# An eleventh receptance before the experts, its result in the place of a recurrent matrix

## The chip, the core and the metric

One core of one Trainium2 chip runs the whole program. The engines are TensorE (PE, matrix products; PEld is its loading of weights), VectorE (DVE), ScalarE (ACT), GpSimd (POOL) and SyncE (SP), whose queue issues most DMA transfers. The metric is device time in microseconds; of several runs the median is given. Less is better.

## What is computed

128 sequences of 64 steps with 256 values each go through four layers. Each layer's result is added to the running x.

```python
x = x + L0(cond, x)        # a gated recurrence: r, z sigmoids, candidate tanh
x = x + L1(x, ids, cond)   # 16 experts, chosen by a hash of the token, times a receptance
x = x + L2(cond, x)        # a recurrence with one gate
x = x + L3(x, cond)        # a plain tanh recurrence
```

The change is about the receptance of the second layer. Here is its core, cut:

```python
xprev = concatenate([shift_state[:, None, :], x[:, :-1]], axis=1)
xk = x + (xprev - x) * time_maa_k      # goes to the experts
xr = x + (xprev - x) * time_maa_r
...
y = out_pad[slot].reshape(B, T, D)     # the experts' rows, back in place
r = sigmoid(einsum('btd,ed->bte', xr, w_recept))
return r * y
```

So for each step of time a receptance r can be computed as soon as the first layer has given x at this step and at the one before. It is needed only when y is there.

## The kernel before

Values lie with the 256 features in two halves on the 128 partitions, and the 128 sequences beside one another. Two steps of time make a **pair**; there are 32 pairs, n = 0 to 31. A product with a weight matrix that isn't part of a recurrence is done for a pair at a time, with each operand split into a high part in a reduced format and a low rest: three products high*high, high*low, low*high for each of 2 x 2 blocks, 12 matrix instructions 128x128 by 128x256 (`prod_split`, L472). The products inside the recurrences are full f32, eight instructions 128x128 for two halves (`prod32`, L451).

The program has three stages, written one after the other for each engine. The order on each engine is the order in which its code is written; semaphores tie the engines together.

1. **The first scan** (`pair_a`): the gated recurrence over 64 steps t. ScalarE makes the sigmoids and the tanh, VectorE the product r*h (L1317), (z-1)*h (L1320), z*candidate (L1329) and the new h (L1334), and the mixed rows xk of the step before (`mix`, L1202). POOL adds h to x (`step_a`, L1588) and scatters the rows xk to their experts' places in DRAM (L1597). For the last three steps TensorE turns xk (`turn_rows`, L509), ScalarE writes it out as rows (L779) and POOL scatters it. When all is scattered, SP loads the rows of expert 0 (`load_rows`, L355).
2. **The experts**: for each of 16 experts its rows are transposed, split, multiplied with the key matrix (`hidden`, L596), squared, and multiplied with the value matrix (`project`, L610). Expert 0's rows are transposed on TensorE (`turn_first`, L585) and then split by ScalarE (`split_in`, L940) and VectorE (`low_in`).
3. **The second scan** (`pair_c`): layers 2 and 3, pair by pair, staggered, with the gather of the experts' rows y (L1634), their transposes (`turn_y`, L642), and r*y (`gate_y`, L1463).

A **receptance** n needs on VectorE a difference of x (`early_delta`, L1245), a mix (`early_mix`, L1254) and a low half (`early_low`, L1161); on ScalarE a copy that rounds to the high half (`early_high`, L815) and the sigmoid of the product (`early_sig`, L806); on TensorE the 12 products. The tables `xr_slot` and `xrs_of` say where its operand lies, `rr_of` where its result lies until y comes.

Three constants set when the receptances are done. `EARLY` = 10: receptances 0 to 9 are done at the end of the first scan, where rows are on their way to DRAM and back. On VectorE their differences and mixes are put into spare room in the scan: those of receptance n at steps 19 + 4n and 21 + 4n.

```python
if MIX <= t < MIX + 4 * EARLY and (t - MIX) % 4 == 0:
    early_delta((t - MIX) // 4)
if MIX <= t < MIX + 4 * EARLY and (t - MIX) % 4 == 2:
    early_mix((t - MIX) // 4)
```

On TensorE, receptances 0 to 4 lie between the products of the last two steps, 5 to 8 behind them, and the last one behind the transposes of expert 0:

```python
for n in range(5, EARLY - 1):
    early_rec(n)
turn_first()
early_rec(EARLY - 1)
pe.wait_ge(rec_sig, EARLY - 1)
experts(0)
```

`BRIDGE` = 15 and `RA` = 16: receptances 10 to 15 and 16 are done between the experts and the second scan (`first_pair`), and from there each pair n of the second scan does receptance n + `RA`, as long as there is one: pairs 1 to 15. `over_pairs` writes out the first pairs up to `EARLY` - 3, runs the next in a loop of two pairs, and so on. In a pair without a receptance the two transposes of y stand apart, `turn_y` with s = 1 coming later.

Of the kernel before, what the change touches and what calls it, by code (L numbers as in the profile page):

```python
# [39 lines left out]
P = 128  # L40
B, T, D = 128, 64, 256
K = D // P
W = K * B
NP = T // 2
E, F = 16, 512
# [8 lines left out]
U_R, U_Z, U_H, L2_H, L3_H = range(5)  # L54
# [1 line left out]
HI, LO = 0, 1  # L56
AHEAD = 4
HELD = 4
EARLY = 10
RA = 16  # L60
BRIDGE = 15
SLOTS = 11
PLACE = 5
SPLIT = 13
# [6 lines left out]
def wait_past(eng, sem, count):  # L71

    if not isinstance(count, int) or count > 0:
        eng.wait_ge(sem, count)
# [7 lines left out]
def build(nc, x, cond, ids, cmats, mats, smats, vecs, w_key, w_value, out, turned, rows, yrows):  # L82
    with ExitStack() as ctx:
        scope = [ctx]

        def sb(name, shape, dt=F32):
            return scope[0].enter_context(nc.sbuf_tensor(name, shape, dt))
# [11 lines left out]
        wm = sb("wm", [P, 5, K, D])  # L99
# [2 lines left out]
            scope[0] = early  # L102
            wr_g = sb("wr_g", [P, 3, 2, K, D], F32R)
        scope[0] = ctx
        rr_more = sb("rr_more", [P, EARLY - HELD, 2 * W])
        vec = sb("vec", [P, NVEC, K])
        ident = sb("ident", [P, P])
        slot_i = sb("slot_i", [P, T], I32)
# [5 lines left out]
        xrs = [sb("xrs", [P, 2, 2, K, B], F32R)]  # L114
# [7 lines left out]
        with ExitStack() as phase:  # L122
# [6 lines left out]
            eidx = sb("eidx", [P, E, T])  # L129
# [37 lines left out]
        with ExitStack() as phase:  # L167
# [4 lines left out]
            x2s = sb("x2s", [P, 2, 2, K, B], F32R)  # L172
            x3s = sb("x3s", [P, 2, 2, K, B], F32R)
            rr_on = sb("rr_on", [P, (NP - EARLY) * 2 * W])
            yrow = sb("yrow", [P, 4, D])
# [94 lines left out]
        def split_of(tile):  # L270

            return lambda c, k: tile[:, c, :, k, :]
# [2 lines left out]

        wx = wm[:, U_R, :, :]

        def parity(q):

            return (q + RA) % 2  # L280

        def wr_of(m):

# [2 lines left out]
        def rr_of(n):  # L286

            if isinstance(n, int) and n < HELD:
                return rr[:, n, :]
            if isinstance(n, int) and n < EARLY:  # L290
                return rr_more[:, n - HELD, :]
            return rr_on[:, bass.ds((n - EARLY) * 2 * W, 2 * W)]

        def xr_slot(n):

            if n >= EARLY:
                return (xr[0], dx2[0], xr[0], xr[1], dx2[1])[n - EARLY][:, :]
            if n < 6:
                return wsrc[:, n, :, :].rearrange("p k d -> p (k d)")
            if n < 8:  # L300
                return (xr[0], dx2[0])[n - 6][:, :]
            return onehot[:, (n - 8) * E // 2:(n - 7) * E // 2, :].rearrange("p e t -> p (e t)")

        def xrs_of(n):

            if n >= EARLY:
                return {EARLY + 2: x2s, EARLY + 3: x3s}.get(n, xrs[n % 2])
            return xrs[0] if n % 3 == 0 else xsp[:, n % 3 - 1, :, :, :, :]

        def over_pairs(eng, pair_c, first=1):  # L310

            for n in range(first, EARLY - 2):
                pair_c(n, n % 2, n // 2, True)
            full = (NP - RA - 1) // 2
            with eng.Fori(EARLY // 2 - 1, full) as i:
                pair_c(2 * i, 0, i, True)
                pair_c(2 * i + 1, 1, i, True)
            for n in range(2 * full, 2 * full + 2):
                pair_c(n, n % 2, n // 2, True)
            with eng.Fori(full + 1, NP // 2 - 2) as i:  # L320
                pair_c(2 * i, 0, i, False)
                pair_c(2 * i + 1, 1, i, False)
            for n in range(NP - AHEAD, NP + 2):
                pair_c(n, n % 2, n // 2, True)
# [114 lines left out]
        def _(pe):  # L439
# [15 lines left out]
            def receptance(n, halves, bk):  # L455

                pe.wait_ge(xr_lo, n + 1)
                wait_past(pe, rec_sig, n - 1)
                prod_split(bk, S_REC, split_of(halves)).then_inc(rec_mm, 1)
# [140 lines left out]
            def project(e, u, last=False):  # L600

                pe.wait_ge(value_lo, e + 1)
                wait_past(pe, o_ready, (e - 1) * 2)
                if isinstance(e, int) and e == 1:
                    pe.wait_ge(rec_sig, EARLY)
                for f in range(FT):
                    pe.wait_ge(hid_lo, e * FT + f + 1)
                    for s in range(ST):
                        for a, b in ((HI, HI), (HI, LO), (LO, HI)):
                            mm = pe.matmul(OB[2 * u + s // 2][:, (s % 2) * D:(s % 2 + 1) * D],  # L610
                                           hidr[:, a, f, s * P:(s + 1) * P], wvr[:, u, b, f, :],
                                           start=f == 0 and s % 2 == 0 and (a, b) == (HI, HI),
                                           stop=f == FT - 1 and a == LO, skip_group_check=True)
                        if last and f == FT - 1 and s == 1:
                            mm.then_inc(o_half, 1)
                mm.then_inc(o_mm, 1)
# [17 lines left out]
            G, Q, REC, Y = bank[0:2], bank[2:4], bank[4:6], bank[6:8]  # L634
# [29 lines left out]
            def single2(s):  # L664

                pe.wait_ge((x2_first, x2_ready)[s], 1)
                return prod32(step_of((G[0], Q[0])[s], s), wz,
                              lambda k: xs[:, s * W + W + k * B:s * W + W + (k + 1) * B], start=True)

            def first_pair():  # L670
                for n in range(EARLY, BRIDGE):
                    receptance(n, xrs_of(n), REC[n % 2])
                pe.wait_ge(o_ready, E * 2)
                turn_y(0, 0, 0, 1)
                receptance(BRIDGE, xrs_of(BRIDGE), REC[BRIDGE % 2])
                pe.wait_ge(wz_in, 16)
                single2(0)
                turn_y(0, 0, 1, 1, bank[3:4])
                step2(0, 0, 0)
                single2(1).then_inc(x2_used, 1)  # L680
                for s in range(2):
                    turn_y(1, 1, s, 1)
                step2(1, 0, 1, Q)
                receptance(RA, xrs_of(RA), REC[RA % 2])
                for s in range(2):
                    turn_y(2, 0, s, 2)
                proj2(1, 1)
# [18 lines left out]
            def pair_c(n, q, i, ahead):  # L706
                if isinstance(n, int) and n >= NP - 1:
                    if n == NP - 1:
                        last_pair(2 * n, q)
                    return  # L710
                full = ahead and exists(n + RA)

# [18 lines left out]
                if exists(n + 3) and not full:  # L731
                    turn_y(n + 3, 1 - q, 1, i + 2 + q)
                if ahead and exists(n + RA, start=RA):
                    receptance(n + RA, xrs[parity(q)], REC[parity(q)])
                if exists(n - 1):
# [8 lines left out]
        def _(act):  # L744
# [58 lines left out]
            def receptance(n, bk):  # L803
                own_wait()
                act.wait_ge(rec_mm, n + 1)
                act.activation(rr_of(n).rearrange("p (s k b) -> p k s b", s=2, k=K), pair_of(bk), ACT.Sigmoid)\  # L806
                   .then_inc(rec_sig, 1)
# [193 lines left out]
            G, Q, REC = bank[0:2], bank[2:4], bank[4:6]  # L1001
            receptance(EARLY, REC[0])
            high_on(EARLY + 4, EARLY + 1)
            receptance(EARLY + 1, REC[1])
            high_xr(BRIDGE, 0, 1, 4)
            for n in range(EARLY + 2, BRIDGE):
                receptance(n, REC[n % 2])
            high_xr(RA, 1, 0, 2)
            receptance(BRIDGE, REC[BRIDGE % 2])

            def flat(t, c):
                return t[:, c, :, :, :].rearrange("p s k b -> p (s k b)")
# [73 lines left out]
            state2(0, 0)  # L1086
            high_x2(1)
            gate2(1, 0, 1, Q)
            receptance(RA, REC[RA % 2])
            state2(1, 1)  # L1090
            high_x2(2)
            over_pairs(act, pair_c)
# [3 lines left out]
        def _(dve):  # L1096
# [126 lines left out]
            def mix_r(n, p, bufs):  # L1223

                dve.wait_ge(dx2_ready, n + 1)
                wait_past(dve, xr_lo, n + 1 - bufs)
                xr3, dx3 = (v[p][:, :].rearrange("p (s k b) -> p s k b", s=2, k=K) for v in (xr, dx2))
                x3 = xs[:, pair(n)].rearrange("p (s k b) -> p s k b", s=2, k=K)
                for k in range(K):
                    a = dve.scalar_tensor_tensor(xr3[:, :, k, :], dx3[:, :, k, :], vec[:, V_MR, k:k + 1],  # L1230
                                                 x3[:, :, k, :], ALU.mult, ALU.add)
                a.then_inc(xr_ready, 1)

            def deltas(n, p):
                dve.tensor_tensor(dx2[p][:, :], xs[:, pair(n, before=1)], xs[:, pair(n)], ALU.subtract)\
                   .then_inc(dx2_ready, 1)
# [21 lines left out]
            def early_low(n):  # L1258

                dve.wait_ge(xr_hi, n + 1)  # L1260
                f = [xrs_of(n)[:, c, :, :, :].rearrange("p s k b -> p (s k b)") for c in (HI, LO)]
                low(f[LO], xr_slot(n), f[HI], xr_lo)
# [87 lines left out]
            t = T - 1  # L1350
# [9 lines left out]
            early_low(6)  # L1360
            early_low(7)
            low_value(0, 0)
            early_low(8)
            early_low(9)
            dve.wait_ge(x1_ready, T)


# [78 lines left out]
            early_mix(EARLY + 4)  # L1446
            deltas(BRIDGE, 0)
            mix_r(BRIDGE, 0, 3)
# [84 lines left out]
                    .then_inc((x2_first, x2_ready)[s], 1)  # L1533

            def ahead_xr(n):
                deltas(n + 1, n % 2)
                mix_r(n + 1, n % 2, 2)

            dve.wait_ge(xr_lo, BRIDGE)
            ahead_xr(BRIDGE)  # L1540
# [167 lines left out]
```

## Time and profile before

| | |
|---|---|
| median of 3 runs | 776.45 us (776.2 to 778.74) |
| the profiled execution's own time | 776.96 us |
| its span, first to last instruction | 775.2 us |
| granted TensorE clock, mean over the span | 0.998 |
| TensorE busy | 763.2 us, 98% |
| VectorE / ScalarE / GpSimd busy | 620.7 / 500.0 / 227.7 us |

The profile is of one execution. Busy time is the time in which an engine had an instruction in work. The idle time of an engine costs something only where another waits for it, so the table is read together with the waits and with the chain of work that ended last, which is followed back from the last instruction. In a timeline neighbouring instructions of one kind are merged into a row; the number behind the start is the length of the row, and where an engine stood idle in front of it, that time and what ended it stand in brackets. The ends of TensorE's instructions are modelled, so consecutive rows overlap by some 0.15 us; the chain counts each from the end of the one before.

### The profile page before, as it was taken

The page shows a single profiled execution, that of the slowest core. Times are in us where ns is not written, and L with a number is a line of the kernel's source. Part 1 is how long each engine was busy: PE and PEld are TensorE (multiplying, and loading weights), DVE is VectorE, ACT ScalarE, POOL GpSimd, SP SyncE. Part 2 cuts the span into 40 slices and gives each one's busy share as a digit, 9 for nine tenths or more (in the row PEclk, how much of TensorE's full clock was granted, in tenths as well). Part 3 has the DMA queues.
Part 4 walks back from the last instruction along what each step waited for, and adds up shares of the span by engine and source line. Part 5 has one row for each costly group of instructions (what it writes and reads, how often), then busy time and mean ns, then how long its engine had stood idle before and what let it go on. Part 6 is the DMA issues. An engine that isn't in the chain of part 4 may idle for free.

```text
span 775.2 us, 18588 instructions
## 1 busy us (share of the span) xinstructions
PE 763.2 (98%) x6182; PEld 743.8 (96%) x6182; DVE 620.7 (80%) x1439; ACT 500.0 (64%) x1196; POOL 227.7 (29%) x233
## 2 busy tenths in 40 slices
PE   9999999999999999999999999999999999999997
PEld 8999999999999999989999999998999999999996
DVE  5788777777777777869899999988888887777773
ACT  6455655555555555767777777765766766666664
POOL 2112664333333333400000000025344344444411
PEclk9999999999999999999999999999999999999999
DMA  9956665463333333266665675323345445455543
GB/s 329 339 128 175 178 192 143 123 190 86 82 82 82 81 82 82 66 174 191 203 182 170 192 214 165 107 74 104 83 87 113 87 87 113 99 112 119 122 82 68
DMA packets 119060, 104.44 MB, mean 135 GB/s; under 512 B 72675, under 2 KB 97770, under 8 KB 118883
## 3 DMA queue, kind: packets, MB, share of 16 engines
q1 hardware_dynamic: 107970, 78.32, 34.9%
q0 software_dynamic: 10608, 24.77, 15.1%
q10 hardware_dynamic: 432, 0.79, 0.3%
q8 instruction: 19, 0.31, 0.2%
q14 instruction: 31, 0.25, 0.1%
HBM read 54.30 MB, written 49.68 MB: 134 GB/s over the span
## 4 chain that ended last, share of the span: by engine, by line
PE 92%; DVE 3%; DMA 2%; ACT 1%; issue 1%; SPq 0%; ACTq 0%; DVEq 0%; POOLq 0%
PE bank L451 36%; PE bank L472 31%; PE bank L610 12%; PE bank L596 11%; PE bank L642 2%; DMA wsrc<-smats 1%; DMA ein<-rows 1%; DMA yrow<-yrows,slot_i 0%; DMA rows<-ein,slot_i 0%; DMA yrows<-yo 0%; DVE xs L1475 0%; DVE wr_g L1161 0%; DVE rr L1463 0%; DVE pos L1149 0%; DVE bank L1185 0%
## 5 line engine op out<-in xcount | busy, mean ns | idle before, releaser
L451 PE MATMUL bank<-h,wm 128*128 128x128 f32 x2032 | 248.7, 276 | 0.5 <-ACT h L1035 0.4
L451 PEld LDWEIGHTS bank<-h,wm 128*128 128x128 f32 x2032 | 237.5, 192 | 1.4 <-ACT h L1035 0.8
L472 PE MATMUL bank<-xsp,wr_g 128*128 128x256 f32 x1152 | 166.6, 289 | 0.3 <-DVE wr_g L1161 0.2
L472 PEld LDWEIGHTS bank<-xsp,wr_g 128*128 128x128 f32 x1152 | 144.2, 189 | 0.8 <-DVE wr_g L1161 0.4
L1634 POOL DMA_INDIRECT yrow<-yrows,slot_i x64 | 72.1, 1127 | 212.0 <-DMA yrows<-yo 191.5
L1588 POOL TENSOR_TENSOR xs<-xs,h 128x256 f32<-128x256 f32 x63 | 45.5, 723 | 185.7 <-DVE h L1334 177.2
L610 PEld LDWEIGHTS bank<-wvr,hidr 128*128 128x128 f32 x768 | 94.3, 192 | 1.2
L610 PE MATMUL bank<-wvr,hidr 128*128 128x256 f32 x768 | 94.7, 283 | 0.0
L596 PE MATMUL bank<-einr,wkr 128*128 128x512 f32 x384 | 90.1, 391 | 0.0
L596 PEld LDWEIGHTS bank<-einr,wkr 128*128 128x128 f32 x384 | 71.1, 188 | 14.0
L1597 POOL DMA_INDIRECT rows<-ein,slot_i x64 | 75.8, 1185 | 14.3 <-issue 11.5
L871 ACT ACTIVATE rg<-bank 128x256 f32<-128x256 f32 x63 | 24.1, 383 | 78.3 <-PE bank L451 78.0
L451 PE MATMUL bank<-rg,wm 128*128 128x128 f32 x504 | 66.9, 276 | 0.8 <-DVE rg L1317 0.7
L1643 POOL DMA_DIRECT2D out<-h x31 | 30.1, 973 | 127.1 <-ACT h L1041 114.9
L1481 DVE TENSOR_TENSOR gz<-g,xs 128x128 f32<-128x128 f32 x128 | 33.9, 290 | 37.8 <-ACT g L1029 37.8
L451 PEld LDWEIGHTS bank<-rg,wm 128*128 128x128 f32 x504 | 61.5, 191 | 1.3 <-DVE rg L1317 1.2
L1395 DVE TENSOR_TENSOR hsq<-hrel 128x512 f32<-128x512 f32 x64 | 44.2, 692 | 16.5 <-ACT hrel L958 13.1
L472 PE MATMUL bank<-x2s,wr 128*128 128x256 f32 x384 | 53.1, 287 | 0.7 <-DVE x2s L1161 0.7
L472 PE MATMUL bank<-x3s,wr 128*128 128x256 f32 x384 | 53.0, 287 | 0.1
L958 ACT ACTIVATE hrel<-bank 128x512 f32<-128x512 f32 x64 | 38.3, 599 | 22.9 <-PE bank L596 22.1
L1041 ACT ACTIVATE h<-bank,vec 128x128 f32<-128x128 f32 x128 | 40.0, 367 | 19.2 <-PE bank L451 19.2
L1029 ACT ACTIVATE g<-bank,vec 128x128 f32<-128x128 f32 x128 | 40.0, 363 | 19.1 <-PE bank L451 17.9
(155 smaller groups left out, 1246.8 us busy)
## 6 DMA issues: line engine op xcount, KB each, us to landing
rows<-zeros SPq DMA_DIRECT2D x4, 2048.0 KB
wkv<-w_key SPq DMA_DIRECT2D x16, 512.0 KB, 4.2
wkv<-w_value SPq DMA_DIRECT2D x16, 512.0 KB, 5.0
out<-xs SPq DMA_DIRECT2D x31, 256.0 KB, 3.0
out<-h POOLq DMA_DIRECT2D x31, 256.0 KB, 4.1
turned<-quad SPq DMA_DIRECT2D x244, 32.0 KB, 1.8
ein<-turned SPq DMA_DIRECT2D x61, 128.0 KB, 2.1
ein<-rows SPq DMA_DIRECT2D x60, 128.0 KB, 2.8
```

Of the source, the lines that this page charges most:

```text
L451: mm = pe.matmul(dst(o), w[:, k, o * P:(o + 1) * P], rhs(k), start=start and o == 0 and k == 0, stop=k == K - 1, skip_group_check=True)
L472: mm = pe.matmul(pair_of(bk)[:, o, :, :], wr_of(m)[:, m % 3, a, k, o * P:(o + 1) * P], rhs(b, k), start=not seeds and (o, k, a, b) == (0, ...
L596: mm = pe.matmul(HB[f % 2][:, :], wkr[:, u, a, k, f * P:(f + 1) * P], einr[:, b, k, :], start=k == 0 and (a, b) == (HI, HI), stop=k == K - ...
L610: mm = pe.matmul(OB[2 * u + s // 2][:, (s % 2) * D:(s % 2 + 1) * D], hidr[:, a, f, s * P:(s + 1) * P], wvr[:, u, b, f, :], start=f == 0 an ...
L958: act.activation(hrel[:, f % 2, :], HB[f % 2][:, :], ACT.Relu).then_inc(rel_ready, 1)
L1029: act.activation(g2[:, half(k)], pair_of(banks[q])[:, k, s, :], ACT.Sigmoid, bias=vec[:, V_B2, k:k + 1]).then_inc(g_sig, 1)
L1041: a = act.activation(h3[:, 2 * q + s, half(k)], pair_of(banks[q])[:, k, s, :], ACT.Tanh, bias=vec[:, V_B3, k:k + 1])
L1395: dve.tensor_tensor(hsq[:, f % 2, :], hrel[:, f % 2, :], hrel[:, f % 2, :], ALU.mult)\
L1481: dve.tensor_tensor(gz[:, half(k)], g2[:, half(k)], xs[:, bass.ds(t * W + W + k * B, B)], ALU.mult)\
L1588: pool.tensor_tensor(xs[:, at(t)], xs[:, at(t)], h[:, 1 - u, :], ALU.add).then_inc(x1_ready, 1)
L1597: pool.indirect_dma_start(rows, bass.IndirectOffsetOnAxis(slot_i[:, t:t + 1], axis=0), row[:, u, :], None, bounds_check=last_slot, oob_is_ ...
L1634: pool.indirect_dma_start(yrow[:, u, :], None, yrows, bass.IndirectOffsetOnAxis(slot_i[:, t:t + 1], axis=0), bounds_check=zero_row, oob_is ...
```

## The change

Eleven receptances instead of ten are done at the end of the first scan. The result of the eleventh, number 10, is kept where the candidate's recurrent matrix U lies, `wm[:, U_H]`, which the first scan has used for the last time by then; its operand is built in `eidx`, a table of the routing that is dead by then. `rr_more` keeps its size under a new constant, `PACKED`. `BRIDGE` and `RA` grow by one with `EARLY`, so all later receptances are done one pair earlier, and pair 15 of the second scan has none. `n % 2`, which chose between two buffers or banks, is replaced by a count from the first receptance behind the experts. `over_pairs` writes out two more pairs ahead of its first loop, which shrinks by two. The first expert's second product now waits for all eleven sigmoids, since receptance 10 uses one of its banks. The diff, with `n % 2` replaced by `alternate(n)` in six further places left out:

```diff
-EARLY = 10
-RA = 16
-BRIDGE = 15
+PACKED = 10
+EARLY = 11
+RA = 17
+BRIDGE = 16
...
-        rr_more = sb("rr_more", [P, EARLY - HELD, 2 * W])
+        rr_more = sb("rr_more", [P, PACKED - HELD, 2 * W])
...
+        def alternate(n):
+
+            return (n - EARLY) % 2
+
         def parity(q):
 
-            return (q + RA) % 2
+            return alternate(q + RA)
...
             if isinstance(n, int) and n < HELD:
                 return rr[:, n, :]
+            if isinstance(n, int) and n < PACKED:
+                return rr_more[:, n - HELD, :]
             if isinstance(n, int) and n < EARLY:
-                return rr_more[:, n - HELD, :]
+                return wm[:, U_H, :, :].rearrange("p k d -> p (k d)")
             return rr_on[:, bass.ds((n - EARLY) * 2 * W, 2 * W)]
...
+            if n == PACKED:
+                return eidx[:, 0:E // 2, :].rearrange("p e t -> p (e t)")
             return onehot[:, (n - 8) * E // 2:(n - 7) * E // 2, :].rearrange("p e t -> p (e t)")
...
-            for n in range(first, EARLY - 2):
+            even = EARLY + EARLY % 2
+            for n in range(first, even - 2):
                 pair_c(n, n % 2, n // 2, True)
             full = (NP - RA - 1) // 2
-            with eng.Fori(EARLY // 2 - 1, full) as i:
+            with eng.Fori(even // 2 - 1, full) as i:
...
-                if isinstance(e, int) and e == 1:
+                if isinstance(e, int) and e < 2:
                     pe.wait_ge(rec_sig, EARLY)
...
             low_value(0, 0)
-            early_low(8)
-            early_low(9)
+            for n in range(8, EARLY):
+                early_low(n)
             dve.wait_ge(x1_ready, T)
```

**TensorE between the two stages.** The first rows are the end of the first scan's receptances; `ident,ein` are the transposes of expert 0, and the products with `einr` and `hidr` are expert 0 itself. Receptance n reads `xrs` where n is a multiple of three and `xsp` else. Before:

```order
L472 MATMUL bank<-xrs,wr 128x256 x12
L472 MATMUL bank<-xsp,wr 128x256 x24
L585 MATMUL bank<-ident,ein 128x128 x8
L472 MATMUL bank<-xrs,wr 128x256 x12
L596 MATMUL bank<-einr,wkr 128x512 x24
L610 MATMUL bank<-wvr,hidr 128x256 x48
```

and after the change:

```order
L482 MATMUL bank<-xrs,wr 128x256 x12
L482 MATMUL bank<-xsp,wr 128x256 x24
L482 MATMUL bank<-xrs,wr 128x256 x12
L595 MATMUL bank<-ident,ein 128x128 x8
L482 MATMUL bank<-xsp,wr 128x256 x12
L606 MATMUL bank<-einr,wkr 128x512 x24
L620 MATMUL bank<-wvr,hidr 128x256 x48
```

Receptance 9 (`xrs`) now stands ahead of the transposes, and receptance 10 (`xsp`) in the place that it had.

**VectorE at step 61 of the first scan.** `h` and `quad` end the step; `xsp<-wsrc` is the low half of receptance 1, `wkr` the low half of expert 0's key matrix; `rg<-rg,h` is r*h of step 62, and `xk` the mixed rows of step 61. Before:

```order
L1334 TENSOR_TENSOR h<-hh,wh 128x128 x2
L1209 STREAM_TRANSPOSE quad<-xk 128x256
L1161 TENSOR_TENSOR xsp<-wsrc,xsp 128x512
L1161 TENSOR_TENSOR wkr<-wkv,wkr 128x1024
L1317 TENSOR_TENSOR rg<-rg,h 128x128 x2
L1320 SCALAR_TENSOR_TENSOR wh<-zg,h 128x256
L1202 SCALAR_TENSOR_TENSOR xk<-xs,stay,dx 128x128 x2
```

and after the change:

```order
L1344 TENSOR_TENSOR h<-hh,wh 128x128 x2
L1219 STREAM_TRANSPOSE quad<-xk 128x256
L1264 SCALAR_TENSOR_TENSOR eidx<-eidx,vec,xs 128x2x128 x2
L1171 TENSOR_TENSOR xsp<-wsrc,xsp 128x512
L1171 TENSOR_TENSOR wkr<-wkv,wkr 128x1024
L1327 TENSOR_TENSOR rg<-rg,h 128x128 x2
L1330 SCALAR_TENSOR_TENSOR wh<-zg,h 128x256
L1212 SCALAR_TENSOR_TENSOR xk<-xs,stay,dx 128x128 x2
```

The mix of receptance 10 (`eidx`) has come in ahead of two low halves and of r*h.

**ScalarE between the two stages.** Copies to `xsp` and `xrs` are high halves, `rr_more` and `wm` take sigmoids, `einr` is the split of expert 0's rows. Before:

```order
L815 ACTIVATE xrs<-onehot 128x512
L806 ACTIVATE rr_more<-bank 128x2x2x128 x3
L940 ACTIVATE einr<-bank 128x512 x2
L806 ACTIVATE rr_more<-bank 128x2x2x128
```

and after the change:

```order
L825 ACTIVATE xrs<-onehot 128x512
L816 ACTIVATE rr_more<-bank 128x2x2x128
L825 ACTIVATE xsp<-eidx 128x512
L816 ACTIVATE rr_more<-bank 128x2x2x128 x3
L950 ACTIVATE einr<-bank 128x512 x2
L816 ACTIVATE wm<-bank 128x2x2x128
```

One high half and one sigmoid more stand ahead of the split.

## Rows read from the trace of the kernel before

**Rows 1.** The page, its first lines: span, then busy time by engine.
```profile
span 775.2 us, 18588 instructions
PE 763.2 (98%) x6182; PEld 743.8 (96%) x6182; DVE 620.7 (80%) x1439; ACT 500.0 (64%) x1196; POOL 227.7 (29%) x233
```

**Rows 2.** The waits of TensorE: us in total, times, longest; the longest group.
```profile
PE bank L585 <- DMA ein<-rows: 1.9, 1, 1.9
```

**Rows 3.** The chain that ended last, between the stages: start us, us, what.
```profile
325.34 2.41 DMA rows<-ein,slot_i
...
327.84 4.12 DMA ein<-rows
...
333.10 1.41 PE bank L472 x12
```

**Rows 4.** Timeline of all engines between the stages: start us, us, what.
```profile
328.08 0.69 DVE L1161 TENSOR_TENSOR xrs<-onehot,xrs 128x512 fp32r<-128x512 f32 x1
...
328.82 0.60 ACT L806 ACTIVATE rr_more<-bank 128x512 f32<-128x512 f32 x1 [0.29 <-PE bank L472]
...
332.01 1.09 PE L585 MATMUL bank<-ident,ein 128*128 128x128 f32 x8 [1.87 <-DMA ein<-rows]
332.76 1.09 ACT L940 ACTIVATE einr<-bank 128x512 fp32r<-128x512 f32 x2 [1.93 <-PE bank L585]
...
334.35 5.65 PE L596 MATMUL bank<-einr,wkr 128*128 128x512 f32 x24
```

**Rows 5.** The chain in the second scan: pairs 7 and 8, then 16 and 17.
```profile
585.46 1.79 PE bank L451 x16
587.25 2.83 PE bank L472 x24
...
593.72 1.79 PE bank L451 x16
...
659.58 1.79 PE bank L451 x16
661.37 1.42 PE bank L472 x12
...
666.43 1.79 PE bank L451 x16
```

**Rows 6.** Timeline of VectorE in the first scan, steps 53 to 62.
```profile
274.28 0.49 DVE L1317 TENSOR_TENSOR rg<-rg,h 128x128 f32<-128x128 f32 x2 [0.46 <-ACT rg L871]
...
282.32 1.08 DVE L1245 TENSOR_TENSOR onehot<-xs 128x512 f32<-128x512 f32 x1
...
291.93 1.21 DVE L1254 SCALAR_TENSOR_TENSOR onehot<-onehot,vec,xs 128x256 f32<-128x256 f32 x2
...
302.86 0.49 DVE L1317 TENSOR_TENSOR rg<-rg,h 128x128 f32<-128x128 f32 x2 [1.25 <-ACT rg L871]
...
317.98 0.69 DVE L1161 TENSOR_TENSOR xrs<-wsrc,xrs 128x512 fp32r<-128x512 f32 x1
```

**Rows 7.** Timeline of VectorE at the end of step 61.
```profile
311.14 1.09 DVE L1161 TENSOR_TENSOR xsp<-wsrc,xsp 128x512 fp32r<-128x512 f32 x1
312.16 1.21 DVE L1161 TENSOR_TENSOR wkr<-wkv,wkr 128x1024 fp32r<-128x1024 f32 x1
313.29 0.48 DVE L1317 TENSOR_TENSOR rg<-rg,h 128x128 f32<-128x128 f32 x2
...
314.03 0.60 DVE L1202 SCALAR_TENSOR_TENSOR xk<-xs,stay,dx 128x128 f32<-128x128 f32 x2
```

**Rows 8.** Timeline of POOL at the end of step 61.
```profile
310.95 0.73 POOL L1588 TENSOR_TENSOR xs<-xs,h 128x256 f32<-128x256 f32 x1 [2.66 <-DVE h L1334]
```

**Rows 9.** Timeline of TensorE behind r*h at steps 54 and 62.
```profile
275.54 1.90 PE L472 MATMUL bank<-xsp,wr_g 128*128 128x256 f32 x14
...
314.98 0.38 PE L509 MATMUL bank<-ident,xk 128*128 128x128 f32 x2
```

More of the change, by code:

```diff
@@ L306, in xrs_of @@
             if n >= EARLY:
-                return {EARLY + 2: x2s, EARLY + 3: x3s}.get(n, xrs[n % 2])
+                return {EARLY + 2: x2s, EARLY + 3: x3s}.get(n, xrs[alternate(n)])
             return xrs[0] if n % 3 == 0 else xsp[:, n % 3 - 1, :, :, :, :]
         def over_pairs(eng, pair_c, first=1):
-            for n in range(first, EARLY - 2):
+            even = EARLY + EARLY % 2
+            for n in range(first, even - 2):
                 pair_c(n, n % 2, n // 2, True)
             full = (NP - RA - 1) // 2
-            with eng.Fori(EARLY // 2 - 1, full) as i:
+            with eng.Fori(even // 2 - 1, full) as i:
                 pair_c(2 * i, 0, i, True)
@@ L671, in first_pair @@
                 for n in range(EARLY, BRIDGE):
-                    receptance(n, xrs_of(n), REC[n % 2])
+                    receptance(n, xrs_of(n), REC[alternate(n)])
                 pe.wait_ge(o_ready, E * 2)
                 turn_y(0, 0, 0, 1)
-                receptance(BRIDGE, xrs_of(BRIDGE), REC[BRIDGE % 2])
+                receptance(BRIDGE, xrs_of(BRIDGE), REC[alternate(BRIDGE)])
                 pe.wait_ge(wz_in, 16)
@@ L683, in first_pair @@
                 step2(1, 0, 1, Q)
-                receptance(RA, xrs_of(RA), REC[RA % 2])
+                receptance(RA, xrs_of(RA), REC[alternate(RA)])
                 for s in range(2):
@@ L1006, in _ @@
             for n in range(EARLY + 2, BRIDGE):
-                receptance(n, REC[n % 2])
+                receptance(n, REC[alternate(n)])
             high_xr(RA, 1, 0, 2)
-            receptance(BRIDGE, REC[BRIDGE % 2])
+            receptance(BRIDGE, REC[alternate(BRIDGE)])
             def flat(t, c):
@@ L1088, in _ @@
             gate2(1, 0, 1, Q)
-            receptance(RA, REC[RA % 2])
+            receptance(RA, REC[alternate(RA)])
             state2(1, 1)
@@ L1535, in ahead_xr @@
             def ahead_xr(n):
-                deltas(n + 1, n % 2)
-                mix_r(n + 1, n % 2, 2)
+                deltas(n + 1, alternate(n))
+                mix_r(n + 1, alternate(n), 2)
             dve.wait_ge(xr_lo, BRIDGE)
```

## The prediction

> **What bounds the kernel now.** I read the busy shares first: TensorE is busy 763.2 of 775.2 us, 98% [rows 1]. So only two things can shorten the kernel: less work on TensorE, or work put where it now stands idle. The receptance is computed for 32 pairs before and after, so the change can only do the second. Next I read who TensorE waited for. One wait is larger than the others in the middle of the run: 1.9 us on the load of the first expert's rows [rows 2].
>
> The chain of waits and the timeline show how that wait comes about. The last row goes to DRAM in 2.41 us, the load of the rows of expert 0 takes 4.12 us [rows 3], and TensorE has only receptances 5 to 8 to do meanwhile. It runs out of them at 332.01 - 1.87 = 330.14 and starts the eight transposes of expert 0 at 332.01 [rows 4]. Receptance 9 comes behind the transposes and takes 1.41 us on the chain [rows 3]. Between the two scans TensorE has no further gap that the change touches.
>
> The last view is the chain in the last stage. A pair of steps that also computes a receptance has a period of 593.72 - 585.46 = 8.26 us, one that doesn't has 666.43 - 659.58 = 6.85 us [rows 5]. The group that holds the projection and the receptance lasts 2.83 us, the projection alone 1.42 us [rows 5]. Both give 1.41 us for a receptance, and TensorE has no idle time in either kind of pair: there the receptance is paid in full.
>
> **The change, part by part.**
>
> *The receptance that leaves the last stage.* Pairs 1 to 15 of the loop carried receptances 17 to 31; now pairs 1 to 14 carry 18 to 31. Pair 15 becomes one of the shorter kind: **-1.41 us**. Its transposes of y are only put in two halves, as in pairs 16 and later. The copy, the subtractions, the mix and the sigmoid of that receptance lay beside TensorE's work, so their going gives nothing. The receptances between the experts and the scan are again seven (now 11 to 17), with the same buffers and banks, since the alternation is counted from the first of them: 0. Two more pairs of the loop are written out, and one round of the loop goes. Pair 7 was the last written-out one and pair 8 the first of the loop, and the step between them is the 8.26 us above: 0.
>
> *The receptance that comes in front.* Receptance 9 now stands ahead of the transposes and receptance 10 behind them. Behind the transposes nothing changes, 12 products for 12. Ahead of them the 1.41 us fall into 1.87 us of idle time, and 0.46 us of it stay. Receptance 9 is ready to go there: its low half is done at 328.08 + 0.69 = 328.77 [rows 4], before 330.14. Receptance 10 needs the buffer that receptance 7 read. ScalarE's sigmoid of receptance 7 began on its product at 328.82 [rows 4]; the new copy takes that place (about 0.6 us), the low half another 0.69 us, so the operand is there at about 330.1, and TensorE wants it after the transposes, at 333.1 by the chain [rows 3]. ScalarE has one more sigmoid ahead of its split of the transposed rows: receptance 9 would end at 330.14 + 1.41 = 331.55, its sigmoid takes 0.60, and the split starts at 332.76 [rows 4]: 0.6 us to spare. If this cover went, up to 1.41 us would come back. The new wait of the first expert's second product on sigmoid 10 is behind ScalarE's work for the first product, which it must do after that sigmoid anyway: 0. The queues of SP and POOL issue the same instructions in the same order.
>
> *What VectorE does for it.* This is the term that costs. The difference of receptance 10 comes at step 59, in front of the product r*h of step 60. VectorE stood idle for 1.25 us there [rows 6], and a difference takes 1.08 us [rows 6]: 0. The mix comes at step 61, and there is no idle time: the low half of receptance 1 (311.14), the low half of a key matrix (312.16) and r*h of step 62 (313.29) follow one another without a gap [rows 7]. A mix takes 1.21 us [rows 6] and, as 313.29 - 312.16 = 1.13 for an operation of 1.21 shows, the next starts 0.08 before its end: 1.13 us. In exchange the low half of receptance 1 moves away from the addition that POOL starts at 310.95 and ends at 311.68 [rows 8]. Beside that addition it took 1.09 us; such an operation without it took 0.69 us [rows 6, 7]. So it advances the queue by 0.61 instead of 1.02 us, and r*h starts at 311.14 + 1.13 + 0.61 + 1.13 = 314.01, which is 0.72 us later. The other end, where it stays at 1.02, is 1.13 us later.
>
> What of this reaches TensorE? Where r*h was late once, it started at 274.28 and TensorE was through with its product and went on at 275.54, 1.26 us later [rows 6, 9]. At step 62 TensorE went on at 314.98, that is 1.69 us after 313.29 [rows 7, 9]: 0.43 us of slack, so 0.72 becomes 0.29. But what TensorE does next is the transpose of the mixed rows xk of step 61, which VectorE makes right behind: 314.03 + 0.60 becomes 315.35 [rows 7], against 314.98 now: 0.37 and a few hundredths for the hand-over. I take **+0.4 us**; with the long end, 1.13, it is 0.8; with none of it reaching TensorE, 0. A gain is excluded, as VectorE only has more to do ahead of r*h. No wait of TensorE stands from there to the transposes of step 63, which release the last row, so the delay passes through the rows' way to DRAM and back, and shifts both ends of the 1.87 us alike.
>
> The Trainium skill has a rule on this pair of engines (SBUF — State Buffer, Who interferes with whom): a VectorE instruction with two inputs in SBUF and a GpSimd instruction that reads SBUF exclude each other, and the later one waits until the first is through. The trace agrees in kind, but by the rule the low half would have lost 311.68 - 311.14 = 0.54 us, and it lost 0.40. If the mix paid the rule's 0.14 us more, the time would be 775.6 instead of 775.4.
>
> *Sum.* -1.41 + 0 + 0.4 = **-1.0 us** on the profiled execution's own 776.96 us (its span is 775.2), which makes 775.95. That execution lies 0.51 us above the median of the runs, 776.45; from the median the forecast is **775.4 us**, 0.13% below it. About 0.3%, or 2.3 us, is what a measurement of this kernel can tell from no change; the one receptance that the change moves is 1.41 us at most.
>
> **The rivals.**
>
> *The mix costs TensorE nothing.* Then the whole receptance is gained: 776.45 - 1.41 = 775.0. For it: TensorE has 0.43 us of slack to r*h, and the xk of step 61 was ready before it was wanted. Against it: both cushions together are smaller than 0.72 us.
>
> *VectorE stays slow beside POOL.* If the low half of receptance 1 remains at 1.09 us, POOL's work merely sliding along, the delay is 0.8 us and the time 776.45 - 1.41 + 0.8 = 775.8. Against it: POOL's addition is over at 311.68, before the mix is.
>
> *Receptance 10 holds TensorE up (slower).* It stands in TensorE's order between the transposes and the first expert, and waits for VectorE's low half, which waits for ScalarE's copy. Both queues are long there. By the rows it has 333.1 - 330.1 = 3.0 us to spare; beyond that each microsecond late is one lost, and from 4.0 us late the kernel is slower than before. A copy pushed behind two further sigmoids of waiting receptances, 2 x 1.41, and one split of the rows, 1.09 [rows 4], is 3.9 us late; a low half that comes one of its own lengths later still, 4.6 us, makes 776.45 - 1.0 + 1.6 = 777.0. Against it: the written order has the copy ahead of these sigmoids.
>
> *The bubble isn't filled.* If the row load came 1.41 us sooner or receptance 9 started only behind the transposes, the 1.41 us are merely moved, and with the 0.4 us of the mix the time is 776.9. Against it: nothing in the load's chain moves earlier.
>
> **How the numbers follow.** Chances: the forecast 0.66, the mix free 0.14, VectorE slow 0.12, receptance 10 late 0.04, bubble unfilled 0.04. All of these lie between 774.1 and 778.8, so within 0.3% of the median; what is left for either sign is the spread of the runs, one of which stood at 778.74: faster 0.04, same 0.92, slower 0.04. The range takes in the free mix, 775.0, and the slow VectorE, 775.8, and some tenths of spread on each side: 774.7 to 776.5.
>
> **What would show it.** In the changed profile the wait of the transposes on the row load should be about 0.4 to 0.5 us instead of 1.9; the first expert's first product should start some 0.4 us later than 334.35 [rows 4]; r*h of step 62 should start 0.7 us later, with a pause of TensorE before the transposes of step 61; pair 15 should be 1.41 us shorter. I am wrong if the transposes start over 1 us later, if TensorE waits for a low half in front of receptance 10, or if a pair of the last stage has another period than 8.26 or 6.85 us.

## The result and the profile after

The changed kernel takes **775.35 us** in the median of 12 executions (775.16 to 776.15); the kernel before takes 778.28 in 12 executions beside it (776.2 to 778.9). The ratio on record is 0.9975 with a 95% interval of 0.9967 to 0.9984: faster by 0.25%, some 1.9 us. The medians alone stand 2.9 us apart, because the executions of before fall into two groups, five at 776.2 to 777.3 us and seven at 778.1 to 778.9, and their median lies in the upper one. The forecast was 775.4 us, 1.0 us below the 776.45 known then. So the time was met, but the gain over the kernel before is about twice the 1.0 us of the sum: of the three executions known at the forecast only one was long. Where the second microsecond comes from is the main question below.

The page of the profiled execution after (775.56 us) and the waits of TensorE, the line of the row load:

```profile
span 773.8 us, 18503 instructions
PE 762.8 (99%) x6182; PEld 742.6 (96%) x6182; DVE 621.2 (80%) x1439; ACT 500.4 (65%) x1196; POOL 228.7 (30%) x233
```

```profile
PE bank L595 <- DMA ein<-rows: 0.5, 1, 0.5
```

TensorE does the same 6182 products. The wait of 1.9 us [rows 2] is 0.5 us. The timeline after, from step 61 to expert 0 (start, length, engine, what):

```profile
309.87 0.50 DVE L1344 TENSOR_TENSOR h<-hh,wh 128x128 f32<-128x128 f32 x2
...
310.64 1.22 DVE L1264 SCALAR_TENSOR_TENSOR eidx<-eidx,vec,xs 128x256 f32<-128x256 f32 x2
...
311.78 0.68 DVE L1171 TENSOR_TENSOR xsp<-wsrc,xsp 128x512 fp32r<-128x512 f32 x1
...
312.38 1.21 DVE L1171 TENSOR_TENSOR wkr<-wkv,wkr 128x1024 fp32r<-128x1024 f32 x1
...
313.52 0.48 DVE L1327 TENSOR_TENSOR rg<-rg,h 128x128 f32<-128x128 f32 x2
...
314.92 0.44 PE L519 MATMUL bank<-ident,xk 128*128 128x128 f32 x2
...
329.44 0.69 DVE L1171 TENSOR_TENSOR xsp<-eidx,xsp 128x512 fp32r<-128x512 f32 x1 [0.72 <-ACT xsp L825]
...
329.93 1.57 PE L482 MATMUL bank<-xrs,wr 128*128 128x256 f32 x12
...
331.60 0.60 ACT L816 ACTIVATE rr_more<-bank 128x512 f32<-128x512 f32 x1 [0.82 <-PE bank L482]
...
332.01 1.09 PE L595 MATMUL bank<-ident,ein 128*128 128x128 f32 x8 [0.51 <-DMA ein<-rows]
...
332.76 1.09 ACT L950 ACTIVATE einr<-bank 128x512 fp32r<-128x512 f32 x2 [0.56 <-PE bank L595]
...
334.35 5.68 PE L606 MATMUL bank<-einr,wkr 128*128 128x512 f32 x24
```

and of before the one row that these have to be counted from, the new h at the end of step 61:

```profile
310.37 0.49 DVE L1334 TENSOR_TENSOR h<-hh,wh 128x128 f32<-128x128 f32 x2
```

The absolute times deceive: in both executions the first product of expert 0 starts at 334.35 [rows 4]. But the execution after came to this h half a microsecond earlier; what lies ahead of it was that much shorter. That is no work of the change: the changed kernel came to it at 310.17 in another execution (run 6), and the kernel before at 310.11 (run 1). Counted from the h of step 61, r*h of step 62 starts at 3.65 us instead of 2.92 [rows 7], the transposes of xk at 5.05 instead of 4.61 [rows 9], and expert 0 at 24.48 instead of 23.98. Receptance 9 (329.93) lies in the former gap, and its sigmoid (331.60) is done before the split (332.76).

The chain in the second scan after; pair 15 starts at 651.28, and its group of 12 products at 653.06 is without the receptance:

```profile
643.24 1.79 PE bank L461 x16
645.02 2.83 PE bank L482 x24
...
651.28 1.79 PE bank L461 x16
653.06 1.42 PE bank L482 x12
...
654.70 1.79 PE bank L461 x16
...
658.12 1.79 PE bank L461 x16
```

Pair 15 now takes 658.12 - 651.28 = 6.84 us. The pair in front of it takes 8.04 us, which is neither of the two periods in the prediction. But before has the same 8.04 us in its last pair with a receptance, from here to the 659.58 of [rows 5], so the change did not make it:

```profile
651.54 1.79 PE bank L451 x16
```

The end of the chain, the last addition to x, before and after:

```profile
770.52 0.42 DVE xs L1559
```

```profile
769.01 0.43 DVE xs L1569
```

From the start of expert 0 to there it is 436.17 us before and 434.66 after: 1.51 us less, 1.41 of it the receptance. So up to there the two profiled executions differ by -0.50 (their start), +0.50 (VectorE at step 61) and -1.51 us. Without the start that is the sum of the prediction, and it explains 1.0 us, not 1.9.

### The profile page after: what moved, and what is told of

Same layout as the page of the kernel before. It is cut to its first block, busy times and chain, and to the rows that moved or that the text cites. A ratio compares the mean times of both kernels' runs of the same rounds, so it can differ in the third digit from the quotient of the medians.

```text
span 773.8 us, 18503 instructions
## 1 busy us (share of the span) xinstructions
PE 762.8 (99%) x6182; PEld 742.6 (96%) x6182; DVE 621.2 (80%) x1439; ACT 500.4 (65%) x1196; POOL 228.7 (30%) x233
## 4 chain that ended last, share of the span: by engine, by line
PE 92%; DVE 4%; DMA 2%; ACT 1%; issue 1%; SPq 0%; ACTq 0%; DVEq 0%; POOLq 0%
PE bank L461 36%; PE bank L482 31%; PE bank L620 12%; PE bank L606 11%; PE bank L652 2%; DMA wsrc<-smats 1%; DMA ein<-rows 1%; DMA yrow<-yrows,slot_i 0%; DMA rows<-ein,slot_i 0%; DMA yrows<-yo 0%; DVE xs L1485 0%; DVE wr_g L1171 0%; DVE rr L1473 0%; DVE pos L1159 0%; DVE bank L1195 0%
```

## The experiments

**1. The kernel before against itself.** No edit.

> The kernel before, unchanged, against itself. The runs of before lay between 776.2 and 778.9, those of the changed kernel between 775.2 and 776.2, so the ratio of 0.9975 says some 2 us where the sum of the prediction says 1.0. Theory (the sum is whole, the rest is the spread of before): a ratio that holds 1.000, with both halves spread over the same 776.2 to 778.9; a run in the upper part should be longer in a place that the change doesn't touch, at the start above all. Rival (the upper part of the spread belongs to the wait on the row load, which the change has filled): the longer runs show a longer wait there or a lower clock behind it, over 2 us in all.

777.11 us in the median (775.96 to 778.68), ratio to the other executions of before 0.9993 (0.9983 to 1.0002). The profiled execution was a long one, 778.00 us, and shows why. Stretches of it (us, then busy time of PE, PEld, DVE, ACT, POOL, then the granted clock of TensorE as a share of 2.4 GHz, DMA share, GB/s):

```profile
326.00:332.00 6.00, 4.08 (x36) 3.88 (x35) 2.44 (x4) 3.11 (x6) 0.04 (x1) 1.00 0.53 186
332.00:334.00 2.00, 2.00 (x16) 2.00 (x15) 0.83 (x2) 1.09 (x2) 0.00 (x0) 0.72 0.11 38
334.00:336.00 2.00, 2.00 (x9) 1.80 (x9) 0.46 (x1) 0.67 (x2) 0.00 (x0) 0.50 1.05 209
336.00:338.00 2.00, 2.00 (x10) 1.61 (x9) 1.09 (x1) 1.48 (x2) 0.00 (x0) 0.93 1.09 235
```

The same stretch of the profile on which the prediction rests:

```profile
334.00:336.00 2.00, 2.00 (x13) 1.71 (x12) 0.75 (x2) 1.39 (x2) 0.00 (x0) 1.00 0.90 195
```

TensorE waited 1.92 us for the row load, and behind it its clock fell from 2.4 to 1.2 GHz (0.50). The means of 0.72, 0.50 and 0.93 over three stretches of 2 us amount to 1.1 + 2.0 + 0.3 = 3.4 us at half clock. Its timeline, and the store of the last experts' rows in the chain, of this execution and of the profile of before:

```profile
310.11 0.50 DVE L1334 TENSOR_TENSOR h<-hh,wh 128x128 f32<-128x128 f32 x2
...
331.72 1.09 PE L585 MATMUL bank<-ident,ein 128*128 128x128 f32 x8 [1.92 <-DMA ein<-rows]
...
335.03 6.22 PE L596 MATMUL bank<-einr,wkr 128*128 128x512 f32 x24
```

```profile
515.97 2.20 DMA yrows<-yo
```

```profile
514.72 2.18 DMA yrows<-yo
```

From the h of step 61 to the store it is 205.86 us here and 204.35 in the profile of before. The transposes start equally late in both, 21.61 and 21.64 us behind that h, so the difference lies behind them: the half clock costs **1.5 us**. The rival holds in kind, a lower clock behind the wait, but the price is 1.5 us and not the "over 2" that it named. The theory's guess, the start, gives a smaller spread: over the profiled executions of this study the h of step 61 comes between 309.63 and 310.51, and the two profiles with the half clock (310.11 here, 310.39 in run 4) lie within that.

**2. Without VectorE's delay.**

```diff
                 if t == T - 3:
                     early_low(1)
-                    low_key(0, 0)
...
             for n in range(8, EARLY):
                 early_low(n)
+            low_key(0, 0)
```

> The changed kernel, with the low half of expert 0's key matrix moved on VectorE from step 61 to behind the low halves of the receptances, where VectorE waits anyway. Theory (the mix of step 61 delays r*h of step 62 and by it TensorE by 0.43 us): r*h of step 62 starts at least 0.4 us earlier against its own step than in the changed kernel, TensorE's products of step 62 and the transposes of xk have no pause, and the time is 0.4 us under the changed kernel's, about 774.9; the wait on the row load stays at 0.5 us. Rival (the mix was free, the half microsecond is chance): no change, 775.3.

775.38 us in 6 executions (774.90 to 775.63), ratio to before 0.9967 (0.9956 to 0.9979). That is not the 774.9 expected but the rival's 775.3. The changed kernel wasn't run beside it, though, so the time alone doesn't decide. The trace does: r*h of step 62 starts 312.86 - 310.35 = 2.51 us behind the h of step 61 instead of 3.65, expert 0 starts 334.32 - 310.35 = 23.97 us behind it, as before the change, and the wait is 0.51 us. Run 7 repeats it beside the changed kernel.

**3. Receptance 9 back behind the transposes.**

```diff
-            for n in range(5, EARLY - 1):
+            for n in range(5, EARLY - 2):
                 early_rec(n)
             turn_first()
+            early_rec(EARLY - 2)
             early_rec(EARLY - 1)
-            pe.wait_ge(rec_sig, EARLY - 1)
+            pe.wait_ge(rec_sig, EARLY - 2)
...
-            for n in range(EARLY - 4, EARLY - 1):
+            for n in range(EARLY - 4, EARLY - 2):
                 early_sig(n)
...
             split_in(0)
+            early_sig(EARLY - 2)
             early_sig(EARLY - 1)
```

> The changed kernel, but receptance 9 stays behind the transposes of expert 0, with receptance 10 behind it, and their two sigmoids behind the split. Theory (the idle time ahead of the transposes is what pays for the receptance): the wait on the row load is 1.9 us again, the first product of expert 0 starts 1.4 us later than in the changed kernel, and the time is 775.35 + 1.4 = 776.8. Rival (the receptance is gained elsewhere, or its place doesn't matter): within 0.3 us of the changed kernel.

```profile
309.63 0.49 DVE L1346 TENSOR_TENSOR h<-hh,wh 128x128 f32<-128x128 f32 x2
...
331.75 1.09 PE L595 MATMUL bank<-ident,ein 128*128 128x128 f32 x8 [1.89 <-DMA ein<-rows]
...
335.50 5.61 PE L606 MATMUL bank<-einr,wkr 128*128 128x512 f32 x24
```

The wait is back at 1.89 us, and expert 0 starts at 25.87 us, 1.39 us later than in the changed kernel. The seven executions with a mean clock of 0.998 or more have a median of 776.78, as expected; but five of the twelve have 0.995 to 0.997 and take 778.8 to 779.4, so the median of all is 777.54, ratio 1.0004 (0.9993 to 1.0015). With the gap the long executions came back too.

**4. Only VectorE's part, in the kernel before.**

```diff
+                if t == T - 5:
+                    dve.tensor_tensor(extra, xs[:, pair(EARLY, before=1)], xs[:, pair(EARLY)], ALU.subtract)\
+                       .then_inc(extra_ready, 1)
+                if t == T - 3:
+                    dve.wait_ge(extra_ready, 1)
...
+                    for k in range(K):
+                        a = dve.scalar_tensor_tensor(e3[:, :, k, :], e3[:, :, k, :], vec[:, V_MR, k:k + 1],
+                                                     x3[:, :, k, :], ALU.mult, ALU.add)
```

> The kernel before, with nothing but the difference at step 59 and the mix at step 61 of an eleventh receptance added on VectorE, the result unused. Theory: r*h of step 62 starts 0.72 us later against its own step, the transposes of xk of step 61 0.43 us later, and the first product of expert 0 too; the time is 0.4 us over before. Rival (free mix): no change. Rival (VectorE stays slow beside POOL): 0.8 us over before, and the low half of receptance 1 at 1.09 us.

```profile
310.39 0.49 DVE L1348 TENSOR_TENSOR h<-hh,wh 128x128 f32<-128x128 f32 x2
...
311.16 1.21 DVE L1287 SCALAR_TENSOR_TENSOR eidx<-eidx,vec,xs 128x256 f32<-128x256 f32 x2
...
312.30 0.68 DVE L1162 TENSOR_TENSOR xsp<-wsrc,xsp 128x512 fp32r<-128x512 f32 x1
...
312.90 1.21 DVE L1162 TENSOR_TENSOR wkr<-wkv,wkr 128x1024 fp32r<-128x1024 f32 x1
...
314.04 0.48 DVE L1331 TENSOR_TENSOR rg<-rg,h 128x128 f32<-128x128 f32 x2
...
315.43 0.44 PE L510 MATMUL bank<-ident,xk 128*128 128x128 f32 x2
```

r*h starts at 3.65 us, +0.73, and the transposes of xk at 5.04 us, +0.43: both as expected, and the low half of receptance 1 takes 0.68 us, not 1.09. The time can't tell it: 777.43 in the median, ratio 0.9998 (0.9989 to 1.0007), inconclusive. The start of expert 0 isn't to be compared, since this execution also had the half clock behind its wait of 1.91 us (granted clock 0.50 from 334 to 336 us).

**5. The gap filled with useless products, in the kernel before.** This tells the wait from the moved work.

```diff
             for n in range(5, EARLY - 1):
                 early_rec(n)
+            prod_split(bank[5], S_REC, split_of(xrs_of(EARLY - 2)))
             turn_first()
```

> The kernel before, with the 12 products of receptance 8 computed a second time into an unused bank ahead of the transposes of expert 0, the result unused: the idle time is filled, but no work leaves the last stage and none is added on VectorE. Theory (in some executions of before TensorE's clock is at half for some 3.4 us behind the wait of 1.9 us, and the shorter wait keeps it from falling): the wait is 0.5 us, no execution has a clock under 0.998 in the mean, the times lie between 776.0 and 777.6 and the upper part of the spread of before, up to 779, is empty; the median is 0.5 to 1.5 us under that of before, although 12 products were added. Rival (the spread comes from elsewhere, filled idle time is worth nothing by itself): median and spread of before, 777.3 and 776.1 to 779.2. Rival (the products don't fit in the idle time): over before by up to 1.4 us.

```profile
309.91 0.49 DVE L1335 TENSOR_TENSOR h<-hh,wh 128x128 f32<-128x128 f32 x2
...
331.55 1.09 PE L585 MATMUL bank<-ident,ein 128*128 128x128 f32 x8 [0.72 <-DMA ein<-rows]
...
333.89 5.64 PE L596 MATMUL bank<-einr,wkr 128*128 128x512 f32 x24
```

Expert 0 starts at 23.98 us, as in before: the 12 products are free. The wait is 0.7 us, not the 0.5 expected. The median is 776.53 (775.49 to 777.36, two executions below the 776.0 expected) against 777.21 for before beside it, ratio 0.9989 (0.998 to 0.9998), and no execution has a mean clock under 0.998. A kernel that does more work is faster, if by little: the interval ends just under 1. What it shows plainly is the clock, which no longer falls.

**6 and 7. The changed kernel, and the edit of run 2, on one chip.**

> The changed kernel once more, beside the next one on the same chip. Theory: median 775.2 to 775.7, all executions within 1.2 us, none with the lower clock behind the row load.

> The changed kernel with the low half of expert 0's key matrix moved behind the low halves of the receptances, once more, for a comparison on one chip. Theory (the mix of step 61 costs 0.5 us, the start of the run differs by as much between executions and hid it): 0.3 to 0.6 us under the changed kernel of this call in the median. Rival: within 0.1 us of it.

The changed kernel: 775.71 us (775.21 to 776.35), at the upper edge of what was expected, ratio to before 0.9982 (0.9973 to 0.9991). With the key matrix's low half later: **774.96 us** (774.44 to 775.98), ratio 0.9974 (0.9965 to 0.9984).

```profile
310.51 0.49 DVE L1343 TENSOR_TENSOR h<-hh,wh 128x128 f32<-128x128 f32 x2
...
313.02 0.48 DVE L1326 TENSOR_TENSOR rg<-rg,h 128x128 f32<-128x128 f32 x2
...
315.12 0.38 PE L519 MATMUL bank<-ident,xk 128*128 128x128 f32 x2
...
334.49 5.67 PE L606 MATMUL bank<-einr,wkr 128*128 128x512 f32 x24
```

This is run 7. Expert 0 starts at 23.98 us here and at 24.48 in run 6, so the trace says 0.50 us. The medians say 0.75, outside the 0.3 to 0.6 expected; with starts that differ by up to 0.9 us between executions, ten and eleven of them don't tell 0.75 from 0.5. The sign is plain, and this version beats both kernels.

**The clock over all executions.** Only two profiles show the half clock itself, those of runs 1 and 4, each 3.4 us long behind the wait. In the other two profiles with a wait of 1.9 us, of before and run 3, and in all five with 0.5 to 0.7 us, the granted clock stays at 1.00 there. Of the other executions only the mean clock is on record. In every profile the clock is also at half at the very end, behind TensorE's last product, where it delays no product; in the seven profiles without the other half clock this leaves a mean of 0.998 or 0.999. So a mean of 0.997 or less is taken here as the mark of the half clock behind the wait. It can miss some: two executions of before at 0.998 took 778.02 and 778.56 us. The runs 1 to 7, the executions of before beside them and the first twelve of the changed kernel, by the length of the wait for the row load:

| wait | kernels | executions | mean clock 0.997 or less |
|---|---|---|---|
| 1.9 us | before (30 and 26), runs 1, 3, 4 (11, 12, 12) | 91 | 31 |
| 0.5 to 0.7 us | changed (12), runs 2, 5, 6, 7 (6, 11, 11, 10) | 50 | 0 |

The executions with the mark take longer in the mean than those without it, by 1.4 and 1.2 us in the two groups of before, 2.2 us in run 3 and 1.8 us in run 4; the traces say 1.5.

Half a clock at 1.5 us and the moves in the traces add up to what was measured. Beside runs 5 to 7, 9 of 26 executions of before had the mark: 0.35 x 1.5 = 0.5 us on average. The changed kernel should gain 1.41 - 0.5 + 0.5 = 1.4 us there, and 777.21 x (1 - 0.9982) is 1.4. The edit of run 7 should gain 1.41 + 0.5 = 1.9, and 777.21 x (1 - 0.9974) is 2.0. The useless products should gain 0.5; measured are 0.9, with an interval of 0.2 to 1.6. For the first comparison the clock of before's twelve executions is not on record. If its upper group, seven of twelve, is the half clock, that is 7/12 x 1.5 = 0.9 us, an estimate, and with the 1.0 us of the sum it makes the 1.9 measured.

## Why the prediction held where it did, and where it didn't

- **The receptance that leaves the last stage**, -1.41 us: shown. Pair 15 has the shorter form; from expert 0 on the kernel is shorter by 1.51 us; the other 0.1 us is spread over small differences that were not followed up.
- **The receptance in front is hidden**, 0: shown. The wait shrank from 1.87 to 0.51 us, 12 products in it do not move expert 0 (run 5), and taking receptance 9 out of the gap cost 1.39 us (run 3).
- **Receptance 10's operand and the sigmoid ahead of the split**, 0: the low half was there at 329.44 + 0.69 = 330.13, against about 330.1 forecast without the delay, which the shorter start cancels here, and the split had no wait for the sigmoid.
- **VectorE at step 61**, +0.4 us: the mechanism as forecast, the size a little under. r*h came 0.73 us later (0.72 forecast), the transposes of xk 0.43 to 0.44 (0.37 and a hand-over), expert 0 0.50. Runs 2 and 7 take it away by moving another operation. The two rivals on it, a free mix and 0.8 us, are out. So is the further 0.14 us by which the mix might have been slowed beside POOL's addition: it took 1.22 us there. The 1.21 us that priced it [rows 6] had a POOL addition beside it as well (291.74, 0.72 us), so any such loss was in the price already. One argument against the free mix was wrong as a sum: the slack of 0.43 us and the 0.35 us by which xk was early make 0.78 us, not less than 0.72. But they lie on two paths and don't add, and each alone is smaller.
- **The wait as mere idle time: this step failed.** The prediction priced the 1.87 us at what TensorE could do in them, and put what was left of the spread of before down to chance ("the spread of the runs, one of which stood at 778.74"). The runs showed a second price: behind the wait of 1.9 us TensorE ran at 1.2 instead of 2.4 GHz in two of four profiles, for 3.4 us and at a cost of 1.5 us, and 31 of 91 executions have the mean clock that goes with it. The changed kernel removes that too, which no term of the sum had. The profile of before, with its clock of 1.00 as long as TensorE had products, didn't show it, but the 2.5 us between the shortest and the longest of its three times was a hint to ask for more than one execution's clock. Priced from the runs, at 0.35 x 1.5 = 0.5 us, the missing term would have made the sum -1.5 instead of -1.0 us.
- **The number** came out closer than the account deserves, and that is luck in part: 775.4 against 775.35 rests on 776.45, the median of three executions of which two were short. From 778.28, the median of twelve, the same sum gives 777.3.

The Trainium skill (TensorE: Matmul & The Clock Gate, Part 1: The HAM clock gate) says that the clock follows the engine's recent activity, that it has these two levels, and that the chip's look at it isn't tied to the program, so the same kernel may meet it differently from run to run. The traces agree: the same kernel with the same wait, 1.87 us in one execution and 1.92 in the other, kept 1.00 in the first and fell to 0.50 in the second.

What stays open: why about a third, and not more, of the executions of before fall; the runs show only that the share goes to none of 50 with a wait of 0.5 to 0.7 us. The eight transposes follow the wait in every run, and the clock fell while they ran or right behind them (about 333.3 in run 4, 332.9 in run 1), so whether they take part was not told apart from the wait. Why the start of the kernel varies by up to 0.9 us was not tried.

## What to carry to other kernels

A gap on the bounding engine is priced by more than its length where its clock depends on what it did before: fill it, even useless work gained a little here, and look at the granted clock of several executions, since one profile may show the good case. When work is moved into a gap, the engines that prepare it need a gap too; here the mix took back a third of the gain, and putting off an operation that nobody was waiting for gave it back. Compare two traces from a common event just ahead of the change, not by absolute times.

## What the runs showed of the hardware that had not been expected

A wait of 1.9 us on TensorE, between stretches in which it was busy throughout, was enough for its clock to go from 2.4 to 1.2 GHz in two of four profiles, about a microsecond after it had work again and for 3.4 us; 31 of 91 executions have the mean clock that marks it. With a wait of 0.5 to 0.7 us none of 50 has it. Twelve useless products in the wait were worth 0.11% (0.02 to 0.2%) of the time.
